# A decoder of four layers on one core: mask places counted in the first attention, the first cross attention as a pipeline, and expert logits in halves

### What does this kernel compute?

```python
x = _layernorm(x + _L0_attn_ref(...))                                   # local attention, 7 neighbours
x = _layernorm(x + _L0_xattn_ref(x, ctx_2048, mask_BxS2_if0, ...))      # counts places in the mask, pools context rows
...
x = _layernorm(x + _L3_ffn_ref(x, L3_ffn_phi, L3_ffn_W, L3_ffn_b))      # soft experts

def _L3_ffn_ref(x, phi, W, b):
    logits = jnp.einsum('bmd,dnp->bmnp', x, phi)
    dispatch = jax.nn.softmax(logits, axis=0)          # over the 32 sequences
    combine = jax.nn.softmax(logits.reshape(bsz, m, n * p), axis=-1).reshape(bsz, m, n, p)
    slots = jnp.einsum('bmd,bmnp->bnpd', x, dispatch)
    y = jnp.einsum('bnpd,nde->bnpe', slots, W) + b[None, :, None, :]
    return jnp.einsum('bnpd,bmnp->bmd', y, combine)
```

### Which lines change?

It makes the counting part of the local attention: its mask tile is loaded and summed there, twelve comparisons are dealt into each slot of VectorE's stream, and the counts go out at its end, so that the broadcast tile is loaded under the norm pass. The cross attention's groups are written out with two buffers for each tile and eight for the context, and its engines work on neighbouring groups. In the last experts a unit of logits is four sequences by 128 slots instead of two by 256; maximum, subtraction, exponential and sum go by halves of a part, with new lists UN and CN, and the slots are copied out by ScalarE instead of VectorE.

```diff
+                nc.vector.tensor_copy(lf[:], li[:]).then_inc(mask_chain, 1)
+                dve.wait_ge(mask_chain, 1)
+                dve.wait_ge(mask_ready, 3)
+                nc.vector.tensor_tensor_scan(run[:], one[:], lf[:], 0.0, ALU.mult, ALU.add).then_inc(mask_chain, 1)
...
+                nc.vector.tensor_tensor(run[:], run[:], neg[:], ALU.add).then_inc(mask_chain, 1)
...
+            def same_rows():
+                pe.wait_ge(keys_kept, B * KN)
+                pe.wait_ge(mask_hit, L)
+                nc.tensor.matmul(kbank[0:B, 0:L], same[:], hit[:], start=True, stop=True).then_inc(mask_summed, 1)
...
             for t in SLOTS:
                 if has(t - 1):
                     turn_(t - 1)
+                if t == NG:
+                    same_rows()
...
+            def place(j):
+                if 0 <= j < L:
+                    dve.wait_ge(mask_hit if j else mask_chain, j or 7)
+                    nc.vector.tensor_scalar(dump[:], run[:], float(j), 0.0, ALU.is_equal, ALU.max, accum_out=hit[:, j:j + 1]).then_inc(mask_hit, 1)
+            def count():
+                dve.wait_ge(mask_summed, 1)
...
                     leave_keys(PTS * t + j)
+                    place(PTS * (t + 1) + j)
+                    if t == NG and j == 2:
+                        count()
                 for j in range(3, W):
                     if has(t):
                         soft(t, j - 3)
                     if has(t - 1):
                         value(t - 1, j)
                     leave_keys(PTS * t + W + j - 3)
+                    place(PTS * (t + 1) + W + j - 3)
                 leave_keys(PTS * t + PTS - 1)
+                place(PTS * (t + 1) + PTS - 1)
                 for j in range(2):
                     if has(t + 1):
                         times(t + 1, j)
...
+            sp.wait_ge(mask_counted, 3)
+            sp.dma_start(k["plug_d"], cnt[:]).then_inc(k["plug_out"], 16)
...
+            sp.wait_ge(k["plug_out"], 16)
+            sp.dma_start(k["plug"][:], k["plug_d"].rearrange("b t -> (b t)").unsqueeze(0).to_broadcast([L, N])).then_inc(k["plug_in"], 16)
...
-                    for j in range(L):
-                        ins = nc.vector.tensor_scalar(dump[:], cs[:], float(j), 0.0, ALU.is_equal, ALU.max,
-                                                      accum_out=hit[:, j:j + 1])
...
-                    sp.wait_ge(m, 40)
...
+            def context(g):
+                sp.dma_start(cx[g][:], ctxd[g * GB:(g + 1) * GB, 0:L, :].rearrange("b t c -> t b c")).then_inc(loaded[g], 16)
+            context(0)
+            sp.dma_start(nat[:], a["L0_xattn_W_in"]).then_inc(weights_in, 16)
+            for n, w in enumerate((a["L0_xattn_g_res"], a["L0_xattn_b_in"], a["L0_xattn_g_init"][0:D])):
+                sp.dma_start(cols[:, n:n + 1], col(w), allow_slow_non_contiguous=True).then_inc(cols_in, 16)
+            for g in range(1, NG):
+                context(g)
+            for dst, src in k["nat_pieces"]:
+                sp.dma_start(dst, src).then_inc(k["nat_in"], 16)
+            for g in range(NG):
+                sp.wait_ge(loaded[g], 16)
...
+            square_x(0)
+            act.wait_ge(made, 2)
+            nc.scalar.activation(decay[:], decay[:], ACT.Exp, bias=ln_bc[:], scale=-DT).then_inc(decayed, 1)
+            for g in range(NG):
+                act.wait_ge(hsummed, g + 1)
+                if g >= 2:
+                    act.wait_ge(hscaled, g - 1)
+                nc.scalar.activation(rs[g % 2][:], pv[g % 2][:, 0:GT], ACT.Ln, bias=k["eps"][:]).then_inc(hlogged, 1)
+                if g + 1 < NG:
+                    square_x(g + 1)
+                act.wait_ge(hlogged, g + 1)
+                nc.scalar.activation(rs[g % 2][:], rs[g % 2][:], ACT.Exp, scale=-0.5).then_inc(hrooted, 1)
+                act.wait_ge(loaded[g], 16)
+                if g >= 2:
+                    act.wait_ge(weighed, g - 1)
+                for b in range(GB):
+                    nc.scalar.activation(scr[:], cx[g][:, b, :], ACT.Square, accum_out=ss[g % 2][:, b:b + 1]).then_inc(squared, 1)
+                    act.wait_ge(squared, g * GB + b + 1)
+                nc.scalar.activation(ss[g % 2][:], ss[g % 2][:], ACT.Ln, bias=k["eps"][0:L], scale=1.0 / C).then_inc(ss_logged, 1)
+                act.wait_ge(ss_logged, g + 1)
+                nc.scalar.activation(ss[g % 2][:], ss[g % 2][:], ACT.Exp, scale=-0.5).then_inc(rooted, 1)
...
+            select(0)
+            dve.wait_ge(cols_in, 48)
+            dve.wait_ge(turned, 1)
+            nc.vector.tensor_scalar(winT[:], ph[1][:, 0:D], cols[:, 0:1], None, ALU.mult).then_inc(win_kept, 1)
+            for g in range(NG + 1):
+                if g + 1 < NG:
+                    select(g + 1)
+                if g < NG:
+                    scale(g)
+                if g:
+                    join(g - 1)
+                if g < NG:
+                    weigh(g)
+                if g:
+                    add(g - 1)
...
+            mean(0)
+            pe.wait_ge(weights_in, 16)
+            nc.tensor.transpose(ph[1][:, 0:D], nat[:], k["ident"][:]).then_inc(turned, 1)
+            pe.wait_ge(decayed, 1)
+            for g in range(NG):
+                spread_(g)
+                if g == 0:
+                    pe.wait_ge(win_kept, 1)
+                project(g)
+                if g + 1 < NG:
+                    mean(g + 1)
+                pe.wait_ge(loaded[g], 16)
+                pool_(g)
...
-        UN = [3, 2, 2, 3, 2, 2, 2] + [0] * (NP - 7)
-        CN = [0] * 7 + [1, 1, 2, 1, 1, 2] + [0] * (NP - 13)
-        NCH = sum(CN)
-        CB = B // NCH
+        HS, UB, CB = QS // 2, 4, 8
+        UH, CH_ = B // UB, B // CB
+        UN = [2, 2, 1, 2, 1, 2, 1, 2, 1, 2] + [0] * (NP - 10)
+        CN = [0] * 5 + [1, 1, 1, 1, 0, 1, 1, 1, 1] + [0] * (NP - 14)
         U0, C0 = [sum(UN[:j]) for j in range(NP + 1)], [sum(CN[:j]) for j in range(NP + 1)]
-        assert U0[NP] == NP and CB * NCH == B and CB == 4
...
+        def part(q, h, n, width):
+            return LG[q % 2][:, n * width:(n + 1) * width, h * HS:(h + 1) * HS]
...
-            def logits(q, U, u):
+            def logits(q, U, h, u):
                 if U >= 2:
                     pe.wait_ge(kept, U - 1)
-                for b in range(2):
-                    ins = nc.tensor.matmul(bL[U % 2][0:L, b * QS:(b + 1) * QS], xT[:, (2 * u + b) * L:(2 * u + b + 1) * L],
-                                           phi[:, q * QS:(q + 1) * QS], start=True, stop=True)
+                for b in range(UB):
+                    ins = nc.tensor.matmul(bL[U % 2][0:L, b * HS:(b + 1) * HS], xT[:, (UB * u + b) * L:(UB * u + b + 1) * L],
+                                           phi[:, q * QS + h * HS:q * QS + (h + 1) * HS], start=True, stop=True)
                 ins.then_inc(logited, 1)
...
+            def slots_out(n):
+                act.wait_ge(slotted, n + 1)
+                if n >= 2:
+                    act.wait_ge(yed, n - 1)
+                nc.scalar.activation(st[n % 2][:].rearrange("d b s -> d (b s)"), bA[:], ACT.Copy).then_inc(slotsT, 1)
...
+            def exp_(q, G, h, c):
                 act.wait_ge(subbed, G + 1)
-                piece = flat(LG[q % 2][:, CB * c:CB * (c + 1), :])
+                piece = part(q, h, c, CB)
...
                 if has(t):
+                    slots_out(t)
                     cexp(t)
...
-            def slots_out(n):
-                dve.wait_ge(slotted, n + 1)
-                if n >= 2:
-                    dve.wait_ge(yed, n - 1)
-                nc.vector.tensor_copy(st[n % 2][:].rearrange("d b s -> d (b s)"), bA[:]).then_inc(slotsT, 1)
...
+            def maximum(q, U, h, u):
                 dve.wait_ge(kept, U + 1)
                 if u == 0:
                     return
-                pair = lambda n: LG[q % 2][:, 2 * n:2 * n + 2, :]
                 dve.wait_ge(maxed, at[0])
-                link(nc.vector.tensor_tensor(flat(M2[:]), flat(pair(0) if u == 1 else M2[:]), flat(pair(u)), ALU.max))
-                if u == NP - 1:
+                link(nc.vector.tensor_tensor(M4[:], part(q, h, 0, UB) if u == 1 else M4[:], part(q, h, u, UB), ALU.max))
+                if u == UH - 1:
                     dve.wait_ge(maxed, at[0])
-                    link(nc.vector.tensor_tensor(M[:], M2[:, 0, :], M2[:, 1, :], ALU.max))
-
-            def subtract(q, G, c):
+                    link(nc.vector.tensor_tensor(M4[:, 0:2], M4[:, 0:2], M4[:, 2:4], ALU.max))
+                    dve.wait_ge(maxed, at[0])
+                    if q or h:
+                        dve.wait_ge(subbed, (2 * q + h) * CH_)
+                    link(nc.vector.tensor_tensor(M[:], M4[:, 0, :], M4[:, 1, :], ALU.max))
+            def subtract(q, G, h, c):
                 if c == 0:
                     dve.wait_ge(maxed, at[0])
-                piece = LG[q % 2][:, CB * c:CB * (c + 1), :]
```

(131 more changed lines are left out.)

135 lines of the change are left out of this document (56 added, 79 removed).

### What did one profiled run look like?

One profiled execution on the slowest core, in us unless ns is written; L12 is line 12 of the kernel. 1 busy time (PEld: TensorE's weight loads), 2 busy tenths in 40 slices (PEclk: granted clock), 3 DMA queues, 4 the chain that ended last, 5 costly groups with the idle time before them and its releaser, 6 DMA issues. The chain is left out here.

```text
span 8046.9 us, 166421 instructions
## 1 busy us (share of the span) xinstructions
PE 6699.6 (83%) x67266; PEld 4358.9 (54%) x67266; DVE 5224.7 (65%) x9523; ACT 3676.3 (46%) x5956; POOL 1672.9 (21%) x1711
## 2 busy tenths in 40 slices
PE   6738678898879999989988999993888488877998
PEld 4517356666646666655554666661444255545766
DVE  4544598888737777732227777763888466657777
ACT  3433456666546666642224666663211244542222
POOL 2200111111122222210002222221444222211222
PEclk6758779998979999999978999995999688888999
DMA  4520101110114444420014444430000377740000
GB/s 135 170 57 1 26 20 27 30 23 20 28 51 111 108 101 107 111 63 0 0 37 98 108 110 105 102 85 11 1 1 1 74 141 141 146 88 9 7 7 12
DMA packets 597813, 497.14 MB, mean 62 GB/s; under 512 B 260894, under 2 KB 491095, under 8 KB 595319
## 3 DMA queue, kind: packets, MB, share of 16 engines
q1 hardware_dynamic: 588682, 482.32, 25.7%
q10 hardware_dynamic: 8400, 4.58, 0.2%
HBM read 420.96 MB, written 65.32 MB: 60 GB/s over the span
## 5 line engine op out<-in xcount | busy, mean ns | idle before, releaser
L3190 DVE TENSOR_REDUCE L_xattn_mx<-L_xattn_pm 128x1 f32<-128x386 f32 (+2 forms) x4096 | 2098.4, 571 | 658.4 <-PE L_xattn_pm L3054 655.6
L3160 ACT ACTIVATE L_xattn_E<-L_xattn_sc 128x800 f32<-128x800 f32 (+2 forms) x1664 | 1329.6, 837 | 886.2 <-PE L_xattn_sc L3097 695.2
L3054 PE MATMUL L_xattn_pm<-L_xattn_k,L_xattn_qb 128*128 128x386 bf16 (+2 forms) x4096 | 1231.8, 354 | 205.1 <-issue 131.6
L3097 PE MATMUL L_xattn_sc<-L_xattn_QS,L_xattn_KS 128*128 128x200 bf16 (+4 forms) x9728 | 1078.3, 241 | 47.4 <-ACT L_xattn_E L3160 45.9
L3097 PEld LDWEIGHTS L_xattn_sc<-L_xattn_QS,L_xattn_KS 128*128 128x128 bf16 (+2 forms) x9728 | 709.3, 101 | 420.0 <-issue 218.0
L3082 PE MATMUL L_xattn_po<-L_xattn_E,L_xattn_v 128*9 128x100 f32 (+4 forms) x32768 | 926.9, 254 | 0.4 <-ACT L_xattn_E L3160 0.3
L3082 PEld LDWEIGHTS L_xattn_po<-L_xattn_E,L_xattn_v 128*9 128x9 f32 (+4 forms) x32768 | 670.7, 93 | 224.5 <-issue 167.5
L3054 PEld LDWEIGHTS L_xattn_pm<-L_xattn_k,L_xattn_qb 128*128 128x128 bf16 (+1 forms) x4096 | 398.3, 105 | 565.6 <-DVE L_xattn_mx L3190 309.1
L3160 ACT ACTIVATE L_xattn_E<-L_xattn_sc,L_xattn_biasT 128x800 f32<-128x800 f32 (+1 forms) x384 | 353.8, 926 | 375.1 <-PE L_xattn_sc L3097 371.8
L3004 POOL COPY L_xattn_v<-L_xattn_kv 128x1408 f32<-128x1408 f32 x96 | 130.5, 1360 | 1896.5 <-PE L_xattn_po L3082 1896.3
L299 DVE TENSOR_TENSOR l1f_h<-l1f_sg,l1f_u 128x400 f32<-128x400 f32 x256 | 145.6, 571 | 391.8 <-PE l1f_u L274 351.7
(11 more groups left out here) (611 smaller groups left out, 12063.4 us busy)
## 6 DMA issues: line engine op xcount, KB each, us to landing
L_xattn_KS<-kparts SPq DMA_DIRECT2D x576, 361.0 KB
L_xattn_kv<-in_ctx_dram SPq DMA_DIRECT2D x96, 704.0 KB
kparts<-l0a_part SPq DMA_DIRECT2D x32, 1083.0 KB, 5.4
L_xattn_k<-kparts SPq DMA_DIRECT2D x96, 361.0 KB
l0a_kc<-in_ctx_dram SPq DMA_DIRECT2D x32, 704.0 KB
L_xattn_QS<-L_xattn_qparts SPq DMA_DIRECT2D x768, 12.5 KB
L_xattn_KS<-L_xattn_ownparts SPq DMA_DIRECT2D x384, 25.0 KB
l1a_kdram<-l1a_kd SPq DMA_DIRECT2D x64, 117.2 KB
```

What stands on the lines that cost most here:

```text
L3054: nc.tensor.matmul(pm[bank][0:r, 0:width], qb16[p][:, w * WQ:w * WQ + r], k16[p][:, 0 if own else w // (H // 2), cols], start=True, stop=T ...
L3097: ins = nc.tensor.matmul(sc[n % 2][0:r, at:at + GC], KS[p][:, g, first[j]:first[j] + r], QSw[p][:, g * GC:(g + 1) * GC], start=True, stop= ...
L3160: nc.scalar.activation(E[n % NE][0:r, :].rearrange("s (e w) -> s e w", e=2), src, ACT.Exp, bias=0.0 if own else biasT[0:r, j, bass.ds(b, 1 ...
L3190: nc.vector.reduce_max(mx[p][0:r, w, c:c + 1], pm[bank][0:r, 0:min(KW, KEYS - c * KW)], AX).then_inc(z["emptied"], 1)
```

### What were the times without the change?

| what | value |
|---|---|
| measured time, median of 3 | 8041.64 us (8032.08 to 8053.98) |
| profiled execution: time / span | 8049.08 us / 8046.9 us |
| busy PE, DVE, ACT, POOL | 6699.6, 5224.7, 3676.3, 1672.9 us |
| mean granted TensorE clock | 0.886 of full speed |
| the 100 comparisons in the first cross attention | 430.19 to 487 us, one every 0.57 us |
| the last experts' first logits matmul | 7280.06 us |
| PE in a step of the last experts without logits, at full clock | 0.86 + 0.27 + 0.87 + 1.01 + 1.06 = 4.08 us |
| slots copied out by DVE (l3f_st), 128 copies | 0.69 us each |
| sum over sequences (l3f_S), 120 of 100x512 | 0.85 us each on average |

### Faster or slower?

The kernel now needs 1.8% less time.

The changed kernel took 7902.4 us (median of 4 runs, 7898.13 to 7906.4) against 8046.9 us before (median of 4, 8032.08 to 8053.98): a ratio of 0.9823, 95% interval 0.9806 to 0.984, 144.5 us or 1.8% less. The profiled execution of the changed kernel has a span of 7896.4 us, that of before 8046.9.

A forecast was written before the change was run, and what follows sets the result against it. It took PE to be held up by serial preparation and groups in the cross attention and by DVE's double chunks in the last experts: 8042 - 117 + 25 (local attention) - 42 = 7908 us, between 7870 and 7955.

The forecast's parts named there:

- The preparation leaves the path: First cross attention: about 90 us of serial comparisons, small loads and counts broadcast, with PE nearly idle, would leave the path.
- The groups as a pipeline: First cross attention: eight groups, 75 us one after another, would take 45 us overlapped, plus some 8 for load and fill.
- The local attention pays: Local attention: 57 us of comparisons fit DVE's capacity but may delay products for PE; 25 us more with added preparation.
- The last experts' stalls: Last experts: double chunks hold DVE beyond a step; even chunks and 0.69 us a step moved to ACT: 90.4 become 85.
- The price of halved logits: Last experts: a unit as eight records of 128 columns would cost 1.06 us against 0.865; PE work 82.2 us a quarter.
- The last part and the start of the stage: Last experts: the last quarter, its finishing bound by DVE, would take some 5 us less; the prologue would stay.

### Why was the prediction right, and which of its steps missed?

The forecast was 7908 us between 7870 and 7955, 134 less than 8042; the changed kernel took 7902.4 against 8046.9 before, 144.5 less. The main cause of the measured gain is the first cross attention: its preparation, in which VectorE compared a hundred times in series while TensorE waited 58.9 us, left the path, and its eight groups overlap. The stage went from 170.7 to 43.7 us. The second cause is the last experts, 766.8 to 712.1 us, where VectorE no longer holds TensorE up as often. The local attention gives 33.9 us back. The sum of the profiled executions is -127.0 + 33.9 - 54.7 = -147.8 us, with 2.7 more elsewhere. The stages that gain and the one that pays are the ones of the forecast. That the end figure came within 6 us is in part luck: the cost in the local attention was 8.9 us too small, the gains in the cross attention and the last experts 10.0 and 12.7 too small, the time of before was taken 4.9 too low, and inside the last experts a price that was too high stood beside waiting that was too low.

- **The preparation leaves the path (forecast: about 90 us).** With the groups put back one after the other and all else as changed, the stage took 81.96 us; 170.7 - 82.0 = 88.7 us are what taking the preparation out gave. The broadcast of the counts was issued at 432.85 us and the groups began at 450.5 with nothing waiting for it.

- **The groups as a pipeline (forecast: 75 us become 45 plus 8 for the fill, 53).** The direction was right and the size short: load, fill and eight groups took 43.7 us together. The overlap gave 38.3 us over the serial form. The step that was mis-sized is the work of a group on TensorE, which I priced at about 6 us at the granted clock of 0.50, with only a hint that it might rise. TensorE's 113 records took 54.11 us at 0.50 in the serial form and 31.66 in the pipeline. There the clock was 0.50 up to about 467.5 us and 1.00 behind it; it rose after TensorE had been busy for 9.09 of 9.10 us, and from then on a group took about 4 us (the last additions of the second and third group start at 471.72 and 475.64). Load and fill took longer than forecast: the first group's last addition came 15.6 us after the first load. At least 10.4 us of the 38.3 need the higher clock, since 54.11 is more than the whole stage. The clock that counts is that of the new schedule. The Trainium skill ("TensorE: Matmul & The Clock Gate", What's actually happening) says that the default state is the throttled one and that activity releases it; the trace of the pipeline agrees: 0.50, the level of 1.2 GHz, behind the idle start of the stage, and 1.00, the level of 2.4 GHz, once TensorE ran without a break. In the serial groups, busy for 54.11 of 81.96 us with waits in between, it stayed at 0.50.

- **The local attention pays (forecast: 25 us).** It paid 33.9. Without the comparisons the first norm pass came at 408.7 us instead of 435.2, so they cost 26.5 of their 57 us, 5.3 of it by the first twelve, which stand ahead of the first product while TensorE has nothing to do. The other 7.4 are additions of the change besides them, above all the mask's running sum and carry ahead of the first group (the groups' first projections start 5.1 us later). That VectorE had room for the comparisons (26.38 busy of 50 us) did not make them free: TensorE's weight loads waited 23.3 us for products between 150 and 300 us, 10.5 without the comparisons. The mean granted clock from 100 to 400 us was also lower with them, 0.68 against 0.73; what part of the 26.5 this makes is not shown.

- **The last experts' stalls (forecast: 90.4 us a part become 85).** By first slots, 89.4 became 83.5. (A part is 256 of the 2048 slots, which the forecast calls a quarter; a chunk is a portion of its subtraction, exponential and sum.) The account of the loss was right in its size and its place: the two steps with a double chunk and the two behind them took 5.5 to 6.8 us where TensorE needs 4.08, 10.5 us too many in the first part and 8.5 in the second. What the forecast did not separate is the two remedies, and they overlap. The copy alone on ScalarE brought the distance to 84.5 us and the kernel to 7995.4; halves and new lists without it brought 85.0 and, with the rest of the change, 7912.9; both bring 83.5. Halves are not needed at all: one chunk to a step at full width gave 85.0, and with the copy on ScalarE 82.9 and a stage of 705.1 us, 7.0 less than the change. What evenness leaves lies at the end of a part, where the next part's slots wait for Z: that step takes 7.76 us with one chunk to a step and the copy on VectorE.

- **The price of halved logits (forecast: 1.06 us a unit against 0.865).** This step failed. I took the price from the output's eight records of 129 columns, and eight records of 128 columns for logits took 0.87 us. TensorE's work in a part stayed 79.1 us and did not become 82.2. The estimate of 85 came near only because the waiting is larger than I allowed: 4.4 us a part instead of 2.8. TensorE waits in two steps, 0.6 us for sums and 2.8 where the maxima, the fold of the sums (1.38 us) and a half's Z fall together, and returns at a lower clock (0.63 from 7290 to 7293 us).

- **The last part and the start of the stage (forecast: 5 us less, and no change).** The last part went from 100.5 to 84.2 us, 16.3 less. Its steps had no logits, but VectorE's finishing had stretched most of them to 4.5 to 5.65 us; with the copy gone all went at 4.08. With the copy back on VectorE and halves kept it took 90.9. The 5 us of the forecast are too few even for its steps alone: seven of about 4.51 us are 3.1 over 4.08 together, three of about 5.65 and one of 6.57 are 7.2 over, and from 7946 to 7960 us the clock was 0.62. The start took 43.1 us instead of 40.4: in the chain the first half's subtraction and sums stand between the second half's maxima, and both kernels with halves show 43.1, those at full width 39.9 to 40.4.

- **The bounds on VectorE's time.** Its records in a step with one chunk add up to 4.47 us, but steps repeat every 4.09. The Trainium skill ("VectorE: DVE Perf Modes", Two Vector instructions with no wait between them) says under which operand conditions a Vector instruction is held until all earlier ones have finished; the rows here show starts ahead of the recorded end of the one before, as for instructions that are not held. One of the two theories for one chunk to a step without halves reckoned with steps of 4.9 us and a distance of 88 to 90; it was 85.0.

What is left open: stretches whose code is the same differ by more than ten microseconds from one profiled execution to another (from the norm pass behind the cross attention to the last experts, 6692.8 us before, 6690.1 after, 6682.1 with serial groups; the cause is not known). Differences of that size between kernel times are read here from the stage's own window only.

### What carries over to other kernels?

A serial preparation on one engine is worth moving under an earlier stage even if that engine is not idle there: a hundred comparisons of 57 us cost 26.5 in a stage where VectorE was busy half of the time (33.9 with the rest of the counting), and taking them out with the loads around them freed 88.7 us. Portions that are dealt into a stream should not stand where the other engines have nothing to do yet: the first twelve alone cost 5.3 us. When a side task is dealt into portions, compare the length of a step with and without a portion; one portion in a step of 4.08 us was free and two cost 1.4 to 2.7 us in each of two steps, and moving one fixed copy or evening the list each remove most of that, so their gains must not be added. Price a matmul by a row of its own shape, and price a pipeline at the granted clock of rows where TensorE is as busy as it will be.

### What did the runs show of the hardware?

- Halving the moving columns of a float32 matmul, from 256 to 128 with 100 columns of weights, cost nothing in a stream of them: 1.73 us for two units of four records, 1.76 for two of eight. Output records of 129 columns, with the same 100 columns of weights, took 1.06 us for eight where the logits' took 0.87; what of their difference is the odd width, the accumulation or the operands was not tried.
- In the cross attention the granted clock followed the schedule: the same 113 records took 54.11 us in series, all at 0.50, and 31.66 as a pipeline, at 0.50 up to about 467.5 us and at 1.00 behind it.
- Idle time costs TensorE twice: in seven parts the same 5799 records took 579.06 us at a mean clock of 0.94 and 554.93 at 0.98, so TensorE's busy time fell by 24.1 us in a stretch that the copy on ScalarE made 34.8 us shorter.
- VectorE's rate over a chain of operations is higher than the sum of its records: 4.09 us against 4.47 in a step of six instructions.
